# Adding gathered key and value rows to the edge part: on TensorE by identity matmuls, or on VectorE

**Profiler page.** One profiled execution on the slowest core, in us unless ns is written; L12 is line 12 of the kernel. 1 busy time (PEld: TensorE's weight loads), 2 busy tenths in 40 slices (PEclk: granted clock), 3 DMA queues, 4 the chain that ended last, 5 costly groups with the idle time before them and its releaser, 6 DMA issues.

```text
span 12849.0 us, 55197 instructions
## 1 busy us (share of the span) xinstructions
PE 5153.0 (40%) x13727; PEld 2796.8 (22%) x13727; DVE 5378.1 (42%) x8026; ACT 2820.9 (22%) x2709; POOL 7420.7 (58%) x6688
## 2 busy tenths in 40 slices
PE   9455554444433333333343333333324233333334
PEld 6322222222211121122211111212112121121122
DVE  3355555544432433444332344344342333433444
ACT  0022222222211211222121122122122112212222
POOL 2488888888745555556525555555544455555552
PEclk9977777777766666666666666666667666666667
DMA  1233333333332322333213223323222222322331
GB/s 33 49 121 120 121 118 111 121 123 111 114 111 77 106 98 97 100 103 119 92 38 104 94 97 106 98 97 110 95 89 73 90 96 94 115 92 95 108 97 46
DMA packets 402907, 1246.37 MB, mean 97 GB/s; under 512 B 194869, under 2 KB 251766, under 8 KB 357926
## 3 DMA queue, kind: packets, MB, share of 16 engines
q0 software_dynamic: 213664, 428.57, 12.7%
q1 hardware_dynamic: 169030, 468.05, 10.3%
q10 hardware_dynamic: 20160, 349.23, 6.9%
HBM read 807.54 MB, written 437.84 MB: 97 GB/s over the span
## 4 chain that ended last, share of the span: by engine, by line
another core or an unknown queue 25%; DVE 22%; issue 19%; POOL 17%; PE 10%; DVEq 3%; ACT 2%; DMA 1%; SPq 0%; ACTq 0%; POOLq 0%
POOL G L505 16%; DVE SX L1328 5%; DVE QQ L1298 5%; DVE SX L1321 4%; PE PS L590 3%; PE PS L712 2%; DVE al L1308 2%; DVE PX L1305 2%; PE PS L715 2%; DVEq L1329 1%; DVEq L1299 1%; DVE SX L1314 1%; PE PS L736 1%; ACT QQ L901 1%
## 5 line engine op out<-in xcount | busy, mean ns | idle before, releaser
L505 POOL DMA_INDIRECT G<-tabkv,srcI x4704 | 4438.4, 944 | 3568.3 <-DVEq L1329 2127.9
L712 PE MATMUL PS<-G,ident 128*128 128x512 f32 x2352 | 1617.4, 826 | 5128.3 <-ACT G L909 3497.1
L505 POOL DMA_INDIRECT G<-tab,srcI x1568 | 2579.8, 1645 | 731.0 <-issue 501.6
L1305 DVE TENSOR_TENSOR PX<-PS,QQ 128x512 f32<-128x512 f32 x588 | 610.2, 1060 | 4647.5 <-remote 3557.6
L712 PEld LDWEIGHTS PS<-G,ident 128*128 128x128 f32 x2352 | 558.8, 252 | 5767.2 <-ACT G L909 3624.3
L715 PE MATMUL PS<-Wkvp,EA 128*128 128x256 f32 x4704 | 1329.9, 422 | 386.0 <-issue 384.9
L909 ACT ACTIVATE G<-PS 128x512 f32<-128x512 f32 x588 | 351.0, 597 | 5133.1 <-issue 3332.1
L644 PE MATMUL PS<-hid,W2p 128*128 128x512 f32 x1568 | 774.4, 640 | 1419.5 <-ACT hid L827 960.4
L715 PEld LDWEIGHTS PS<-Wkvp,EA 128*128 128x128 f32 x4704 | 1050.9, 223 | 930.3 <-issue 803.1
L918 ACT ACTIVATE S<-SX 128x4480 f32<-128x4480 f32 x84 | 688.2, 8193 | 1279.9 <-DVEq L1329 1264.6
L1328 DVE TENSOR_TENSOR_SCAN SX<-PS,SX 128x456 f32<-128x456 f32 x756 | 763.2, 1082 | 12.2
(11 more groups left out here) (287 smaller groups left out, 4450.0 us busy)
## 6 DMA issues: line engine op xcount, KB each, us to landing
st<-S ACTq DMA_DIRECT2D x84, 2240.0 KB
QQ<-qexp SPq DMA_DIRECT2D x84, 1792.0 KB
EA<-eaT SPq DMA_DIRECT2D x84, 1792.0 KB
st<-S ACTq DMA_DIRECT2D x28, 3668.0 KB
G<-tabkv,srcI POOLq DMA_INDIRECT x4704
xe<-in_edge_attr SPq DMA_DIRECT2D x28, 1792.0 KB
qexp<-zeros SPq DMA_DIRECT2D x28, 1792.0 KB
eaT<-eaC ACTq DMA_DIRECT2D x28, 1792.0 KB
```

Of the source, the lines that this page charges most:

```text
L505: nc.gpsimd.indirect_dma_start(out=G[:, u, t, :], out_offset=None, in_=tab[:, :], in_offset=IND(ap=srcI[:, u, t:t + 1], axis=0)).then_inc( ...
L712: mm(PS[:, b + k, :], ident[:, :], G1[:, u, 8 * s + 4 * k:8 * s + 4 * k + 4, :], start=True, stop=False, skip_group_check=True)
L1305: tt(PR[:, 8 * s:8 * s + 8, :], kv_of(b)[:, :, 0:D], Qf[:, :, 1 + 8 * s:9 + 8 * s].rearrange("p d t -> p t d"), ALU.mult).then_inc(k_used, 1)
```

**Starting point.**

| what | us |
| --- | --- |
| time, median of 3 runs (lowest to highest) | 12879.86 (12839.82 to 12920.56) |
| profiled execution's own time | 12850.77 |
| its span | 12849.0 |
| GpSimd busy | 7420.7 (58%) |
| VectorE busy | 5378.1 (42%) |
| TensorE matmuls busy | 5153.0 (40%) |
| ScalarE busy | 2820.9 (22%) |

**Task.**

```python
for l in range(L):                                    # 3 layers
    h = _ln(x, n1g[l], n1b[l])
    xi, xj = (h[dst], h[src])
    q = (xi @ Wq[l] + bq[l]).reshape(-1, H, HD)
    kn = (xj @ Wkn[l] + bkn[l]).reshape(-1, H, HD)
    ke = (edge_attr @ Wke[l] + bke[l]).reshape(-1, H, HD)
    vn = (xj @ Wvn[l] + bvn[l]).reshape(-1, H, HD)
    ve = (edge_attr @ Wve[l] + bve[l]).reshape(-1, H, HD)
    alpha = (q * (kn + ke)).sum(-1) / scale
    amax = jax.ops.segment_max(alpha, dst, num_segments=n)
    ex = jnp.exp(alpha - amax[dst])
    den = jax.ops.segment_sum(ex, dst, num_segments=n)
    alpha = ex / (den[dst] + 1e-16)
    msg = ((vn + ve) * alpha[..., None]).reshape(-1, D)
    agg = jax.ops.segment_sum(msg, dst, num_segments=n)
    ...
```

**Patch.** TensorE's identity matmuls and ScalarE's value copies are dropped. VectorE waits for the gathered rows and for the edge part; it adds the key rows to the edge part in PSUM, adds the edge values onto the gathered rows in G1, and then forms the product as before. One semaphore, raised after the product, frees the PSUM pair.

```diff
@@ TensorE
                         for s in range(PT):
-                            pe.wait_ge(got1[u][s], l * (NCH // 2 * 128) + i * 128 + 128)
-                            if s == PT - 1:
-                                pe.sem_inc(seen1, 1)
                             b = 2 * ((u * PT + s) % 3)
                             free = 2 if u == 0 and s < 2 else 1
-                            pe.wait_ge(v_moved, n * PT + s + free)
-                            for k in range(2):
-                                mm(PS[:, b + k, :], ident[:, :], G1[:, u, 8 * s + 4 * k:8 * s + 4 * k + 4, :],
-                                   start=True, stop=False, skip_group_check=True)
+                            pe.wait_ge(kv_used, n * PT + s + free)
                             for j in range(4):
                                 last = mm(PS[:, b + j // 2, 2 * P * (j % 2):2 * P * (j % 2) + 2 * P], EA[:, u, 4 * s + j, :], Wkvp[:, :],
-                                          start=False, stop=True, skip_group_check=True)
+                                          start=True, stop=True)
                             last.then_inc(kv_ready, 1)
@@ ScalarE
                     n = l * NCH + c
-                    for s in range(PT):
-                        b = 2 * ((u * PT + s) % 3)
-                        act.wait_ge(k_used, n * PT + s + 4)
-                        f(G1[:, u, 8 * s:8 * s + 8, D:2 * D], kv_of(b)[:, :, D:2 * D], ACT.Copy).then_inc(v_moved, 1)
                     if ahead:
                         query(n + 1)
@@ VectorE
                         for s in range(PT):
                             b = 2 * ((u * PT + s) % 3)
+                            steps = slice(8 * s, 8 * s + 8)
+                            dve.wait_ge(got1[u][s], l * (NCH // 2 * 128) + i * 128 + 128)
+                            if s == PT - 1:
+                                dve.sem_inc(seen1, 1)
                             dve.wait_ge(kv_ready, n * PT + s + 1)
-                            tt(PR[:, 8 * s:8 * s + 8, :], kv_of(b)[:, :, 0:D],
-                               Qf[:, :, 1 + 8 * s:9 + 8 * s].rearrange("p d t -> p t d"), ALU.mult).then_inc(k_used, 1)
+                            tt(kv_of(b)[:, :, 0:D], kv_of(b)[:, :, 0:D], G1[:, u, steps, 0:D], ALU.add)
+                            tt(G1[:, u, steps, D:2 * D], kv_of(b)[:, :, D:2 * D], G1[:, u, steps, D:2 * D], ALU.add)
+                            settle()
+                            tt(PR[:, steps, :], kv_of(b)[:, :, 0:D],
+                               Qf[:, :, 1 + 8 * s:9 + 8 * s].rearrange("p d t -> p t d"), ALU.mult).then_inc(kv_used, 1)
```

More of the change, by code:

```diff
@@ L177, in build @@
         kv_ready = sem("kv_ready")
-        k_used = sem("k_used")
-        v_moved = sem("v_moved")
+        kv_used = sem("kv_used")
         d1_ready, e1_ready = sem("d1_ready"), sem("e1_ready")
@@ L899, in query @@
                     act.wait_ge(q_in, n * 16 + 16)
-                    act.wait_ge(k_used, n * PT + 3)
+                    act.wait_ge(kv_used, n * PT + 3)
                     f(Qf[:, :, 1:CX], Q1.rearrange("p c d -> p d c"), ACT.Copy).then_inc(q_flat, 1)
@@ L1239, in _ @@
             dve.sem_inc(seen1, 2)
-            dve.sem_inc(k_used, 3)
-            dve.sem_inc(v_moved, 3)
+            dve.sem_inc(kv_used, 3)
             dve.sem_inc(q_flat, 1)
```

**After the run.** Change in run time: -2.9%.

The kernel after the change takes 12492.65 us (median of 4 runs, 12487.77 to 12496.61) beside 12859.84 us for the kernel before in the same comparison: a ratio of 0.9711, 95% interval 0.9664 to 0.9758, so 2.9% faster. The experiments further down ran beside the kernel before at 12607.03 us (median of 13 runs) or 12890.48 us (one run), and the kernel after was not run again there. So each is compared by its ratio to the kernel before of its own comparison; where it is set against the kernel after, the times themselves are given too, as the two ways can differ by 2%.

The account below looks back on a forecast made before the run. The prediction took GpSimd's gather pace to bound the edge chunks: 12850 - 2128 = 10722 us, with some 300 us of waits left standing, for a forecast of 11000 us, range 10650 to 12950.

Parts of the forecast that it names:

- The wait on TensorE, whose matmuls had been done.: Edge chunks: VectorE's 3540.8 us idle goes with running gathers and the wait on TensorE, whose matmuls were done.
- The reason for the gain: Edge chunks: without waits on gathers or copies, TensorE's edge part lies ready before VectorE asks.
- If the idle time is gone, ... the chunks run at GpSimd's pace.: Edge chunks: VectorE's 60 us stays under the gathers' 70 us, giving at most 12850 - 2128 = 10722 us.
- The 70 us of gathers a chunk: GpSimd in each edge chunk: 56 gathers, 0.94 us each and 0.30 us between, about 70 us.
- The additions' price: VectorE, 588 pieces: two additions each at the product's 1060 ns, 1246 us, about 15 us a chunk, hidden.
- The other side: Edge chunks: gathers hold the idle time, 2.3 us come behind in each of 84, 13070 us; slower by over 1%: 0.23.
- at most 2128 us to be had: Edge chunks: GpSimd's 2127.9 us wait for VectorE to finish an earlier chunk, taken off 12850 us for 10722 us.

Follow-up runs that it names:

- 32 records a piece: Kernel after the change with the four 256-column edge matmuls of a piece split into eight of 128 columns: 13408.97 us, 1.0627 of the kernel before.

**Why the prediction was wrong.**

The forecast was 11000 us, 14% below the kernel before; the kernel took 12492.65 us, 2.9% below it. The main cause of the measured 2.9%: while GpSimd issues gathers, TensorE's weight loads and matmuls count as done for VectorE at a pace of one every 1.40 us, whatever their size, and that sets VectorE's pace. The change takes 8 of the 24 such instructions of a piece (8 edges per partition) away. Putting two identity matmuls back on TensorE alone, with VectorE and ScalarE left as after the change, lost the whole gain: 12700.52 beside 12607.03 us, 1.0064 of the kernel before, where the change has 0.9711.

- **"The wait on TensorE, whose matmuls had been done."** This step failed. The prediction read the records of TensorE's matmuls, which ended long before VectorE started, and took them for pieces that were ready; so it expected that without the waits on gathers and copies TensorE's edge part would lie ready before VectorE asks. What VectorE waits for is not the matmul but the semaphore that TensorE raises behind it, and that came late. In the kernel before, the matmuls of one piece (the second line below) are recorded to end at 8116.12 us; the increment of the semaphore comes at 8129.96 us, and VectorE's product starts at 8129.98 us:

```profile
8112.51 1.88 PE L712 MATMUL PS<-G,ident 128*128 128x512 f32 x4
8114.23 1.89 PE L715 MATMUL PS<-Wkvp,EA 128*128 128x256 f32 x8
```

```profile
8112.77 17.19 another core or an unknown queue
8129.96 0.02 issue
8129.98 0.06 DVE PX L1305
```

  The first two lines are from TensorE's timeline, the other three from the chain of releases. The Trainium skill, on the page "Perfetto Trace Analysis", section "Per-instruction lifecycle: what the profiler-reported window actually captures", says of TensorE that the profile has a start and an estimated end, and that the propagation of semaphores is hidden. This trace agrees, with 14 us between the recorded end and the increment; for a piece in a pause of the gathers it is 0.01 us (8181.11 and 8181.12). The matmuls themselves are not what is late. Soon after the gathers stop, the increments of two or three pieces come in one burst, 0.12 us apart (8173.41, 8173.53 and 8173.66 us), while 24 instructions take TensorE 3.4 us even at its quickest. So the work had been done, and its completion was passed on late, at a pace that goes by the number of instructions: VectorE's pieces came 22.4, 33 and 45 us apart for 16, 24 and 32 of them.
- **The reason for the gain.** The prediction put it on TensorE no longer waiting for gathers and copies. The run with the two identity matmuls put back had neither wait and kept none of the gain, so that the kernel got faster was foreseen with a reason that brought nothing; what helped was the smaller number of TensorE's instructions.
- **"If the idle time is gone, ... the chunks run at GpSimd's pace."** The prediction had TensorE's edge part ready before VectorE asks, since it no longer waits for gathers or copies. That holds for one chunk in two: VectorE goes through six of seven pieces without a wait, and the chunk takes 58 us. Then TensorE's increments are behind, and in the next chunk, of 127 us, five pieces wait for them, about 75 us in all (5.17, 18.57, 19.98, 20.01 and 11.58). VectorE's wait for unnamed releases fell from 3540.8 to 2996.0 us, not to zero; GpSimd's wait for VectorE fell by 433 us, not by 2128. With three quarters of the edge matmuls left out the time did drop to 0.892 of the kernel before, so GpSimd's pace does lie behind the waits on TensorE, as predicted, but the waits that the remaining 16 instructions a piece cause were put at nearly nothing.
- **The 70 us of gathers a chunk** as the floor was also too low. With three quarters of the edge matmuls left out, a chunk took 78 us, at 1.37 to 1.40 us a gather in place of 1.25.
- **The additions' price** was 1246 us by the product's 1060 ns. They took 695 and 680 ns, 808 us together, and little of it shows: with the additions left out the time was 0.9727 of the kernel before, beside 0.9711 with them, and by the times themselves 217 us less (12275.49 and 12492.65 us, of different comparisons). That the additions would be mostly hidden was right; that they would be hidden under the gathers was right only in part, since it is the wait for TensorE's increments that hides them.
- **The other side**, that the idle time stays with the gathers and 2.3 us a chunk come behind it (13070 us), had half of it: the idle time did mostly stay, but it goes by the number of TensorE's instructions, so it shrank with them. Gathers of half the bytes (one run) left both the spacing (22.4 us) and the ratio (0.970) where they were.

Why a third fewer instructions gave only 4 us a chunk in the middle of a layer: the gathers of two chunks (140 us) now run in one go, but the long chunk can't end while they run. From the end of the last gather it needs about 18 us until its last piece starts and 28 us for that piece, the reduction and the scans, and GpSimd idles these 45.57 us, once in a pair. Before, it idled after each chunk's gathers, 20.75 and 35.15 us in two neighbours.

**What to carry to other kernels.**

When an engine waits on TensorE and the profile shows the matmuls long done, look at when the semaphore was raised, or at whether the spacing of the waiting engine's work is a multiple of TensorE's instruction count; don't take a matmul's recorded end for the time at which another engine can go on. Where GpSimd issues indirect gathers without a pause, as in this kernel's layer loops, count TensorE's instructions and not its columns or its busy time: fewer and wider matmuls pay, and here most of what VectorE's additions cost was hidden. A bound from one engine's idle time ("at most 2128 us to be had") says what is there, not what the change frees; ask which wait comes next.

**What the runs showed of the hardware.**

While gathers were issued, TensorE's instructions were passed on as done at one weight load or matmul record per 1.40 us, for matmuls of 128 and 256 columns, and with some of 512 among them, alike: pieces of 16, 24 and 32 records came 22.4, 32.9 to 33.6, and 44.8 to 45.5 us apart. Gathered rows of half the bytes changed nothing.

The trace's semaphore events show what is slow. Behind a stretch of gathers the increments of two or three pieces come in a burst: 0.092 us apart for pieces of 16 records, 0.125 us for 24 and 0.159 us for 32. That is 5 to 6 ns a record, far less than the matmuls can take, so the later pieces of a burst had run before it, and their completion was held up in order. The times of these events can be trusted to 0.02 us, which is how long after one VectorE starts (8129.96 and 8129.98 us). With 32 records a piece the starts of TensorE's own instructions also came 1.40 us apart, so with enough of them under way the hold-up reaches back to the engine. There are 117 such gaps in the kernel before and 42 in the kernel after. Every burst comes 8 to 25 us after the last gather was issued (9.0 us in the median before, 17.4 us after), and none comes while gathers are being issued.

TensorE's clock is not the reason: between 8240 and 8318 us of the kernel after the granted clock was 0.52 of full speed, the lower of its two levels (1.2 of 2.4 GHz) for nearly all of it, and a piece of 16 records took 22.4 us there. In the last chunk of a layer, with no gathers, it took 2.3 us (four pieces, 32 matmul records, in 9.29 us from 6391.97 on) at a granted clock of 0.77. The view of the slow stretch and of one with the gathers just begun (columns: stretch, its length, busy us of each engine with its number of instructions, granted clock, DMA share, GB/s):

```profile
8178.00:8200.00 22.00, 10.17 (x32) 8.11 (x32) 21.48 (x28) 6.99 (x1) 16.51 (x19) 0.61 0.62 232
...
8240.00:8318.00 78.00, 15.12 (x32) 10.06 (x32) 15.15 (x21) 2.65 (x1) 58.36 (x62) 0.52 0.29 89
```

Gathers run in both stretches, at about 0.8 a microsecond. In the first, with large transfers of edge data and results under way beside them (232 GB/s), 32 matmul records pass in 22 us; in the second 32 pass in 78 us. So the gathers alone don't make the rate slow at once: it sets in some 20 us after a pause in them has ended, as read from where VectorE's pieces stop coming quickly.

The Trainium skill, page "SBUF — State Buffer", section "SBUF: two separate sides", has TensorE's and ScalarE's ports wait for nobody, and DMA traffic not slowing compute. The bursts agree with it as far as they show that the matmuls had run. For the time of a kernel it would be misread as a promise that VectorE gets TensorE's results promptly under gathers, which the spacings above contradict.

What holds the completions up is open. It is not the loading of instructions: between 6811 and 9340 us of the kernel after, the trace has no packet on the two DMA queues that carry instructions. The semaphore events of the gathers, the records of the trace itself (every run here was traced) or another path that they share may be it; no run tells. Left open with it: whether 1.40 us a TensorE record and the 1.37 to 1.40 us a gather of the run with one matmul a piece are the same thing, and why the slow rate sets in late.
